# Gate row carried in the expert queue and multiplied in the expert block, closing pass of two VectorE additions, tables numbered by partition

### Which function is being tuned?

```python
mod = (_silu(L0_c) @ L0_wmod).reshape(16, 6, 1, 128)
sa, ca, ga, sb, cb, gb = (mod[:, i] for i in range(6))       # one row of 128 per batch each
ga = (2 * (ga >= 0) - 1) * jnp.maximum(jnp.abs(ga), 0.25)    # gb likewise
x = x + ga * attention(_layernorm(x) * (1 + ca) + sa)
h = _layernorm(x) * (1 + cb) + sb
normed = _rmsnorm(h, norm_weight)
probs = softmax(normed @ router_weight.T)
topk_w, topk_idx = top_k(probs, 2); topk_w = topk_w / sum(topk_w)
for e in range(8):
    gate, up = split(normed @ gate_up_weight[e].T)
    moe_out += combine[..., e, None] * ((_silu(gate) * up) @ down_weight[e].T)
return x + gb * (h + clip(residual_alpha, -0.5, 2.0) * moe_out)
```

### What was edited?

- A queue row grows from 130 to 258 fp32 numbers: behind the channels, the weight and the row number it has the batch's `gb * alpha` row. In the pipeline SyncE loads that row of DRAM by a broadcasting DMA into all 128 partitions and 4 places of `pl` for each batch (`load_gates`), after the earlier send from that half of `pl` has landed; GpSimd waits for it ahead of sending.
- In the expert block the scaling with the weight becomes one VectorE instruction that also multiplies with the gate row which came along in `xb`.
- The closing pass no longer loads and multiplies `gba`. VectorE does both additions; GpSimd has no part in it.
- Result rows in `ydram` are numbered by partition, so that a chunk of 4 tokens of a partition is one piece of 2 KB of DRAM and no longer four of 512 bytes. The stores to `out` keep their pieces.

```diff
-PAYW = D + 2
+PAYW = 2 * D + 2
...
-        gba = stq[:, :, :, :].rearrange("p a j n -> p (a j n)").rearrange("p (b d) -> p b d", d=D)
...
+            def load_gates(u):
+
+                need(sp, scat[par(u)], half(u) * (DMA * 4))
+                row = modrow[col(u), 4 * D:5 * D].rearrange("(o k) d -> o k d", o=1).to_broadcast([P, 2 * T, D])
+                gates = pl[:, par(u), :, :, D + 2:PAYW].rearrange("p t k d -> p (t k) d")
+                sp.dma_start(gates, row).then_inc(gate_in[par(u)], DMA)
...
                 if front:
                     keys_out(f)
+                if norm:
+                    load_gates(u)
                 if attn:
                     load_bc(a)
                 if front:
...
             load((0, 0), UNR2, queues_written)
-            sp.wait_ge(s["pv_done"], 4 * B)
-            gb_rows = modrow[:, 4 * D:5 * D].rearrange("(o b) d -> o b d", o=1)
-            sp.dma_start(gba[:, :, :], gb_rows.to_broadcast([P, B, D])).then_inc(s["gba_in"], DMA)
...
-            yv = ydram.rearrange("(k n p) d -> p k n d", p=P, k=2)
+            yv = ydram.rearrange("(k p n) d -> p k n d", p=P, k=2)
             ov = out.rearrange("b (t p) d -> p (b t) d", p=P)
             for n in range(NCH):
                 for k in range(2):
-                    sp.dma_start(ybuf[k][:, n * TCH * D:(n + 1) * TCH * D].rearrange("p (t d) -> p t d", d=D),
-                                 yv[:, k, n * TCH:(n + 1) * TCH, :]).then_inc(s[f"yin{n}"], DMA)
+                    sp.dma_start(ybuf[k][:, n * TCH * D:(n + 1) * TCH * D],
+                                 yv[:, k, n * TCH:(n + 1) * TCH, :].rearrange("p n d -> p (n d)"))\
+                      .then_inc(s[f"yin{n}"], DMA)
...
-                    ts(ysb[:, slot(b), :], YP[b[1] % 2][:, 0:D], xb[:, slot(b), D:D + 1], None, ALU.mult)\
+                    stt(out=ysb[:, slot(b), :], in0=YP[b[1] % 2][:, 0:D], scalar=xb[:, slot(b), D:D + 1],
+                        in1=xb[:, slot(b), D + 2:PAYW], op0=ALU.mult, op1=ALU.mult)\
                         .then_inc(s["y_ready"], 1)
...
-            dve.wait_ge(s["gba_in"], DMA)
-            bch = TCH // T
+            dve.wait_ge(s["base_ready"], B)
             for n in range(NCH):
                 dve.wait_ge(s[f"yin{n}"], 2 * DMA)
                 c0, c1 = n * TCH * D, (n + 1) * TCH * D
                 tt(ybuf[0][:, c0:c1], ybuf[0][:, c0:c1], ybuf[1][:, c0:c1], ALU.add).then_inc(s["sum1"], 1)
                 dve.wait_ge(s["sum1"], n + 1)
-                for m in range(bch):
-                    y = ybuf[0][:, c0 + m * T * D:c0 + (m + 1) * T * D].rearrange("p (t d) -> p t d", d=D)
-                    last = tt(y, y, gba[:, n * bch + m:n * bch + m + 1, :].to_broadcast([P, T, D]), ALU.mult)
-                last.then_inc(s["sum2"], 1)
+                tt(xall[:, c0:c1], xall[:, c0:c1], ybuf[0][:, c0:c1], ALU.add).then_inc(s["sum3"], 1)
...
                     need(pool, s["pl_ready"], num(q) + 1)
+                    need(pool, gate_in[par(q)], (half(q) + 1) * DMA)
...
-            pool.wait_ge(s["base_ready"], B)
-            for n in range(NCH):
-                pool.wait_ge(s["sum2"], n + 1)
-                c0, c1 = n * TCH * D, (n + 1) * TCH * D
-                G.tensor_tensor(xall[:, c0:c1], xall[:, c0:c1], ybuf[0][:, c0:c1], ALU.add).then_inc(s["sum3"], 1)
...
-                c[:, C_IDS + 2 * (T * b + t) + k] = (k * NTOK + b * S + t * P + p).astype(np.int32).view(np.float32)
+                c[:, C_IDS + 2 * (T * b + t) + k] = (k * NTOK + p * NT + T * b + t).astype(np.int32).view(np.float32)
```

More of the change, by code:

```diff
@@ L196, in adaln_kernel @@
             oh_ready tot_ready dif_ready ex_ready rank_done pos_ready bank_free pd_ready w_ready
-            den_ready q_out k_out dest_ready c0_ready id_ready scat0 scat1""".split()
+            den_ready q_out k_out dest_ready c0_ready id_ready scat0 scat1 gate_in0 gate_in1""".split()
         s = {n: sem(n) for n in names}
@@ L200, in adaln_kernel @@
         bc_in, scat = [s["bc_in0"], s["bc_in1"]], [s["scat0"], s["scat1"]]
+        gate_in = [s["gate_in0"], s["gate_in1"]]
         DMA = 16
@@ L288, in adaln_kernel @@
         GUB, XP, YP = (SC[:, 0:2, :], SC[:, 2:4, :]), (OB, FA), (FB, BK)
-        names2 = """table_step table_ready pad_ready padded z_wgu wgu_ready gba_in xt_done xts_ready gu_done
+        names2 = """table_step table_ready pad_ready padded z_wgu wgu_ready xt_done xts_ready gu_done
             sg_ready hid_ready y_done y_ready yin0 yin1 yin2 yin3 yin4 yin5 yin6 yin7
-            sum1 sum2 sum3 out_done""".split()
+            sum1 sum3 out_done""".split()
         s.update({n: sem(n) for n in names2})
```

### Where does the old version spend its time?

One profiled execution on the slowest core, in us unless ns is written; L12 is line 12 of the kernel. 1 busy time (PEld: TensorE's weight loads), 2 busy tenths in 40 slices (PEclk: granted clock), 3 DMA queues, 4 the chain that ended last, 5 costly groups with the idle time before them and its releaser, 6 DMA issues.

```text
span 489.3 us, 12543 instructions
## 1 busy us (share of the span) xinstructions
PE 378.9 (77%) x3935; PEld 306.6 (63%) x3936; DVE 310.4 (63%) x928; ACT 267.5 (55%) x467; POOL 249.4 (51%) x306
## 2 busy tenths in 40 slices
PE   3628898988898988889886108999999999899100
PEld 1415676666666656556554108999999999899100
DVE  2616898888878888879977532555455555455293
ACT  1426796768657776776754123656556665565000
POOL 3011245668665568847787740444444444444363
PEclk9968999889799799999977557999999999999655
DMA  8356656656645456564780124222212221221393
GB/s 271 68 140 155 154 138 157 152 151 167 158 113 130 123 162 160 142 150 114 216 332 30 33 78 123 60 54 66 65 52 56 64 58 45 60 60 50 102 304 114
DMA packets 56002, 59.04 MB, mean 121 GB/s; under 512 B 7167, under 2 KB 48128, under 8 KB 55712
## 3 DMA queue, kind: packets, MB, share of 16 engines
q1 hardware_dynamic: 51648, 50.15, 39.5%
q0 software_dynamic: 4320, 8.47, 5.3%
HBM read 34.81 MB, written 24.23 MB: 121 GB/s over the span
## 4 chain that ended last, share of the span: by engine, by line
PE 47%; issue 15%; SPq 9%; DMA 8%; DVE 7%; POOL 5%; another core or an unknown queue 4%; ACT 3%; POOLq 0%; DVEq 0%; ACTq 0%
PE SC L650 19%; PE SC L501 6%; PE BK L664 4%; PE FB L664 4%; PE OB L523 4%; ACT pt L683 3%; POOL queue L1143 2%; DVE pt L1067 2%; SPq L390 2%; DMA qdram<-rope 1%; DMA kdram<-rope 1%; SPq L432 1%; PE FB L564 1%; SPq L400 1%
## 5 line engine op out<-in xcount | busy, mean ns | idle before, releaser
L1163 POOL DMA_INDIRECT ydram<-ysb,xb x71 | 69.8, 983 | 99.6 <-DVE ysb L1053 98.3
L683 ACT ACTIVATE pt<-SC 128x1536 f32<-128x1536 f32 x64 | 92.7, 1449 | 46.4 <-PE SC L501 29.3
L650 PE MATMUL SC<-xTs,wgu 128*128 128x128 f32 x852 | 110.1, 280 | 3.6 <-issue 2.3
L650 PEld LDWEIGHTS SC<-xTs,wgu 128*128 128x128 f32 x852 | 102.7, 195 | 5.6 <-issue 5.2
L871 DVE SCALAR_TENSOR_TENSOR pt<-pt,cst 128x1024 f32<-128x1024 f32 x64 | 79.4, 1240 | 15.5 <-ACT pt L683 15.3
L501 PE MATMUL SC<-stq,stk 24*128 24x256 f32 (+1 forms) x1024 | 68.3, 375 | 24.4 <-ACT pt L683 12.1
L1143 POOL DMA_INDIRECT queue<-pl,dest x64 | 71.4, 1115 | 19.7 <-issue 18.9
L501 PEld LDWEIGHTS SC<-stq,stk 24*128 24x128 f32 x1024 | 52.4, 201 | 42.2 <-issue 16.3
L785 ACT ACTIVATE wgu<-gu,ws 128x704 f32 x71 | 62.1, 875 | 19.6 <-issue 19.4
L523 PE MATMUL OB<-pt,va 128*32 128x256 f32 (+1 forms) x1024 | 64.5, 351 | 7.7 <-issue 3.9
L792 ACT ACTIVATE sg<-SC 128x384 f32<-128x384 f32 x71 | 34.9, 491 | 60.7 <-PE SC L650 56.8
(11 more groups left out here) (148 smaller groups left out, 599.0 us busy)
## 6 DMA issues: line engine op xcount, KB each, us to landing
stk<-kdram SPq DMA_DIRECT2D x64, 96.0 KB
stq<-qdram SPq DMA_DIRECT2D x64, 96.0 KB
xb<-queue SPq DMA_DIRECT2D x71, 65.0 KB
kdram<-rope SPq DMA_DIRECT2D x32, 128.0 KB
qdram<-rope SPq DMA_DIRECT2D x32, 128.0 KB
bc<-modrow SPq DMA_DIRECT2D x16, 256.0 KB
pt<-ydram SPq DMA_DIRECT2D x16, 256.0 KB, 5.1
gu<-gup SPq DMA_DIRECT2D x1, 2816.0 KB, 12.8
```

Of the source, the lines that this page charges most:

```text
L650: last = mm(GUB[b[1] % 2][:, n, c * P:(c + 1) * P], wgu[:, b[1] % 2, n, c * P:(c + 1) * P], xTs[:, b[1] % 2, :], start=True, stop=True)
L683: af(pt[:, j, :, 0:S + P], SC[:, :, 0:S + P], ACT.Exp, scale=SCALE).then_inc(s["exp_done"], 1)
L1163: G.indirect_dma_start(ydram, bass.IndirectOffsetOnAxis(xb[:, slot(b), D + 1:D + 2].bitcast(u32), 0), ysb[:, slot(b), :], None, bounds_che ...
```

### What were the times without the change?

| | before |
|---|---|
| time, median of 3 runs | 492.74 us (488.98 to 504.03) |
| the profiled execution | 491.38 us, span 489.3 us |
| PE, PEld busy | 378.9 us (77%), 306.6 us (63%) |
| DVE, ACT, POOL busy | 310.4 us (63%), 267.5 us (55%), 249.4 us (51%) |
| first stage, expert stage, closing pass | 0 to 288 us, 292 to 459 us, 459 to 489 us |
| DMA | 59.04 MB in 56002 packets |

### What was expected?

PE was taken to bound the first and expert stages, the DMA engines the changed closing pass. 4 us gained and 1.5 to 2 lost made about 2.5 us faster: 490 us, range 483 to 499.

### What happened to the run time?

Change in run time: +10.0%.

| | before | after |
|---|---|---|
| time, median | 492.94 us (10 runs) | 542.03 us (10 runs, 536.97 to 547.11) |
| ratio | | 1.100, 95% interval 1.095 to 1.106 |
| profiled execution | span 489.3 us | span 541.0 us |
| first stage, until the first block load is issued | 291.8 us | 350.0 us (+58.2) |
| expert stage, until the first load of the closing pass | 167.5 us | 170.5 us (+3.0) |

What follows compares the result with a forecast made beforehand.

Steps and rivals of the forecast that it cites:

- What the new load costs: First stage: gates and wider queue rows raise DMA busy from 0.55 to about 0.7; 0 to 3 us for 16 batches.
- Who would notice: First stage: keys and queries are loaded a pass ahead and PE bounds at 53 of 60 us, so little shows.
- The rival named: First stage: traffic and SyncE's longer order delay each batch 0.9 us, 14 us in all, 503 us; slower by over 2% 0.10.
- The closing pass: End of kernel: two VectorE additions a chunk, no GpSimd, DMA engines become the limit; 3 to 5 us gained.
- The expert stage: Expert block: two-factor scaling and double-size loads stay beneath PE, busy 59.3 of 60 us; about 0.5 us shows.

Runs made afterwards that it cites:

- the five kernels of the experiments: The changed kernel with gate rows for two batches only, four copies, gate load last, no gate loads, two copies: 487.45, 492.78, 529.76, 480.82, 499.8 us.

### Why was the prediction wrong?

The prediction was 490 us, within 2%, range 483 to 499. The measured time was 542.03 us, 1.100 of before.

**What the new load costs: this step failed.** The prediction priced the gate load by its bytes: 256 KB more per batch in a DMA system busy 0.55, and about 1 us of SyncE's issue time, together 0 to 3 us for all 16 batches. The load is a broadcast: 512 packets that all read the same 512 bytes of DRAM. With little beside it, it took 6.5 to 7.0 us from first to last packet, in the full pipeline 7.4 to 10.1 us, where a load of four times the bytes and packets that read 16 rows took 4.1 us. Issuing it took SyncE 1.5 to 4.0 us in a full pass, not about 1. With each gate row four times in DRAM, and nothing else changed in the packets, the load took 2.0 us alone and the kernel 492.8 us instead of 542.0. That is the main cause of the outcome: 49 us of slowdown by the medians, 46 us by the ratios to the kernel before (1.100 and 1.007), hang on how often one piece of DRAM is read. With two copies it was 3.1 to 3.2 us and 499.8 us.

**Who would notice: this failed with it.** The prediction said that keys and queries are loaded a pass ahead and that TensorE bounds the stage, so a transfer ahead of them would hide. But SyncE issues everything of a pass in one order, and the transfers land in it. The slow load stood ahead of the modulation rows and the queries; GpSimd's wait for the modulation rows rose from 4.7 to 112.0 us, SyncE's wait for the queries to reach DRAM from 10.0 to 42.0 us, TensorE's busy time in the stretch from 120 to 180 us fell from 53.1 to 47.8 us, and the mean pass of the pipeline went from 14.3 to 18.9 us. The Trainium skill, DMA: Bandwidth & Descriptors, section "Queues, rings and completion order", says that on each of the DMA engines descriptors of one ring are consumed in ring order. The trace agrees: in the pass that begins at 157.13 us the gates' packets ran from 163.9 to 172.3 us. One of the gate load's 16 completion increments came at 165.5 us, and eight of the 128 packets of the modulation rows, issued behind it, started from 165.9 us; the other fifteen came from 168.1 to 172.7 us, and the other 120 packets ran from 168.0 to 173.3 us. With the gate load moved behind the modulation rows and the queries the kernel took 529.8 us, ratio 1.085 instead of 1.100, and 92.1 us of GpSimd's waiting were for the gates. What a pass can hide is little: with four copies such a load took 3.9 to 6.3 us in the full pipeline (2.0 us alone), the first stage was 9 us longer than in the kernel before, and GpSimd waited 33.1 us for the modulation rows.

**The rival named was half right and priced too low.** The prediction's way to the slow side was traffic and SyncE's longer order delaying each batch by 0.9 us, 503 us in all. The delay was 58.2 us over 16 batches, 3.6 us each. SyncE's order had its part in it; traffic had none that shows: with rows of 258 numbers and no gate loads the first stage was as long as before (291.0 against 291.8 us until the first block load).

**The closing pass: right in its mechanism, too small in its size.** The prediction let two VectorE additions take the place of an addition, two multiplications and GpSimd's addition, and the DMA engines bound the pass. GpSimd left it, VectorE's chunk went from 0.68 + 1.70 to 0.69 + 0.69 us, and the DMA engines became its limit, all as forecast. Forecast were 3 to 5 us, measured 9.5 us (30.0 to 20.5), and 8.5 to 9.4 us in the five kernels of the experiments. Two terms were off. One is the full rate of the DMA engines: the prediction took 268 GB/s, by dividing the 212 GB/s of the old pass by its busy share of 0.79, at which 6.3 MB are 23.5 us, and then 21 us for the larger pieces; measured were 307 GB/s at a share of 0.92, and 20.5 us for the whole pass from its first load, where the prediction began to count at 461 us. The other is the end of the old pass: the gain was reckoned from 487 us, but the old profile ends at 489.3 us, from which its own 482 to 484 us would be 5 to 7 us gained. The Trainium skill, SBUF — State Buffer, section "Who interferes with whom", says that a VectorE instruction with two inputs in SBUF contends with a GpSimd instruction that reads SBUF. The trace of the kernel before agrees: the pair of multiplications took 0.76 us with GpSimd idle and 1.70 us when it began while GpSimd's addition ran. VectorE's addition took 0.69 us with GpSimd idle and 1.13 us in the one chunk where GpSimd's addition had begun ahead of it. In the other six chunks VectorE's addition began first, by 0.08 to 0.16 us, and kept its 0.68 to 0.69 us, while GpSimd's addition took 1.64 to 1.73 us instead of 1.26.

**The expert stage: right.** Forecast was about 0.5 us. In the profiled execution after it was 3.0 us longer, but the five kernels of the experiments, which have the same expert stage, took 167.8 to 168.0 us against 167.5, so the wider rows and the scaling with two factors cost 0.3 to 0.5 us; where the other 2.5 us of that one execution came from was not followed up.

Sum: +58 us in the first stage, +3 in the expert stage, -9.5 in the closing pass, 51.7 us by the profiled executions. What stays open is where in the path to DRAM the reads of one piece are held up; the runs show the dependence, about 12 to 16 ns for each read, and not the place. The odd offsets of the destination (520 bytes into rows of 1032) were the same in the loads that took 2.0 us, so they are not it.

### What carries over to other kernels?

Price a broadcasting load by how often it reads one piece of DRAM, not by its bytes alone, and look at the time from its first packet to its last: the DMA busy share hides it (0.58 in the stage that it had stretched by 58 us, 0.61 without it). Where such a row must be loaded, lay it several times side by side in DRAM and let each place read its own copy; here four copies, written once, took the kernel from 542.0 to 492.8 us, which is still no gain over the kernel before (ratio 1.007). Before a transfer goes into a queue that issues a whole pipeline in order, find out what stands behind it in the same pass and who waits for that; a gain of 9.5 us at the end of the kernel was real, and the price per batch, paid sixteen times, was not seen.

### What did the runs show of the hardware that was not expected?

- 512 packets of 512 bytes that read one piece of DRAM took 6.5 to 7.0 us, those that read two pieces 3.1 to 3.2 us, those that read four 2.0 us, all with the same destinations and with packets of 25 to 27 ns each in the median.
- In the closing pass the packets of 2 KB took 84 ns in the median, and those of 512 bytes in the kernel before 28 ns, which is 112 ns for 2 KB: a quarter less DMA time by the byte. The issue of the 16 loads fell from 13.0 to 8.4 us.
- Of VectorE and GpSimd, the one that began second was slowed in the old closing pass. VectorE's addition of 128x512 numbers took 1.13 us behind GpSimd's start and GpSimd's 1.64 us behind VectorE's, against 0.69 and 1.26 us undisturbed:

```profile
464.78 1.26 POOL L1172 TENSOR_TENSOR xall<-xall,pt 128x512 f32<-128x512 f32 x1 [6.74 <-DVE pt L1067]
465.45 1.13 DVE L1063 TENSOR_TENSOR pt<-pt 128x512 f32<-128x512 f32 x1 [0.82 <-DMA pt<-ydram]
...
479.08 0.68 DVE L1063 TENSOR_TENSOR pt<-pt 128x512 f32<-128x512 f32 x1
479.23 1.64 POOL L1172 TENSOR_TENSOR xall<-xall,pt 128x512 f32<-128x512 f32 x1 [0.69 <-DVE pt L1067]
```
